# Block attention and FFN on eight cores: two units per visit, dense probabilities, three accumulators in the prologue, another load order and earlier DMA transposes

**Trace summary.** The page is one execution under the profiler, slowest core; times in us unless marked ns, Lnnn a source line. Parts: engine busy times, 40 slices in busy tenths (PEclk is TensorE's granted clock), DMA queues, the critical chain, the costliest instruction groups (busy, mean ns, idle before and its releaser), DMA issues.

```text
span 1560.1 us, 23950 instructions; the slowest of 8 cores (1551.6 to 1560.1 us)
## 1 busy us (share of the span) xinstructions
PE 1499.3 (96%) x8421; PEld 696.5 (45%) x8576; DVE 743.0 (48%) x1186; ACT 365.2 (23%) x561; POOL 221.5 (14%) x325
## 2 busy tenths in 40 slices
PE   3989999999999989999999999999999999999997
PEld 1444444444444434444444444444444444444443
DVE  1434765345553454534555255543564535555332
ACT  1552330133301333012320233102330023300110
POOL 4301113212011120121002200022000220011001
PEclk9999999999999999999999999999999999999998
DMA  9994998399742997124562355624563255513411
GB/s 151 191 173 72 142 211 169 74 177 191 169 104 60 213 211 205 46 107 144 169 176 61 129 156 162 155 69 135 173 166 108 74 176 167 164 55 123 156 46 54
DMA packets 107812, 213.95 MB, mean 137 GB/s; under 512 B 56880, under 2 KB 60976, under 8 KB 106672
## 3 DMA queue, kind: packets, MB, share of 16 engines
q0 software_dynamic: 26624, 90.19, 30.6%
q1 hardware_dynamic: 81072, 122.22, 25.5%
HBM read 222.87 MB, written 33.55 MB: 164 GB/s over the span
## 4 chain that ended last, share of the span: by engine, by line
PE 90%; DMA 7%; issue 1%; ACT 1%; DVE 1%; POOL 0%; POOLq 0%; DVEq 0%; ACTq 0%; SPq 0%
PE ps_f L621 40%; PE ps_f L637 21%; PE ps_a L516 12%; PE ps_a L494 7%; PE ps_a L575 7%; DMA ring<-wqk 3%; DMA wv_s<-wv 2%; DMA wqk_s<-ring 2%; PE ps_t L561 1%; PE ps_s L535 1%; PE ps_t L548 1%; PE ps_s L590 0%; ACT x1T L766 0%; ACT x L735 0%; DVE hT L886 0%
## 5 line engine op out<-in xcount | busy, mean ns | idle before, releaser
L621 PE MATMUL ps_f<-x1T,ring 128*128 128x512 bf16 x2991 | 678.2, 379 | 10.6 <-issue 5.8
L621 PEld LDWEIGHTS ps_f<-x1T,ring 128*128 128x128 bf16 x3072 | 293.8, 98 | 345.9 <-issue 2.6
L637 PE MATMUL ps_f<-wd_s,hT 128*128 128x512 bf16 x1505 | 334.0, 379 | 2.7 <-DVE hT L886 1.0
L876 DVE SCALAR_TENSOR_TENSOR th<-th,ps_f 128x512 f32<-128x512 f32 x192 | 132.0, 688 | 395.3 <-ACT th L777 394.8
L637 PEld LDWEIGHTS ps_f<-wd_s,hT 128*128 128x128 bf16 x1536 | 149.9, 98 | 180.4 <-issue 1.5
L777 ACT ACTIVATE th<-ps_f 128x512 f32<-128x512 f32 x192 | 114.6, 597 | 391.8 <-PE ps_f L621 391.8
L516 PE MATMUL ps_a<-xT_s,ring 128*128 128x512 bf16 x757 | 174.7, 382 | 4.6 <-DMA ring<-wqk 4.1
L886 DVE TENSOR_TENSOR hT<-th,ps_f 128x512 bf16<-128x512 f32 x192 | 132.0, 688 | 65.0 <-PE ps_f L621 62.1
L933 DVE SCALAR_TENSOR_TENSOR x<-ps_f,x 128x512 f32<-128x512 f32 x64 | 44.3, 692 | 185.4 <-PE ps_f L637 185.4
L516 PEld LDWEIGHTS ps_a<-xT_s,ring 128*128 128x128 bf16 x768 | 75.3, 98 | 96.8 <-issue 8.2
L575 PE MATMUL ps_a<-wo_s,aoT 128*128 128x512 bf16 x497 | 114.6, 379 | 2.4 <-ACT aoT L758 1.3
(11 more groups left out here) (58 smaller groups left out, 755.2 us busy)
## 6 DMA issues: line engine op xcount, KB each, us to landing
ring<-wgu_s SPq DMA_DIRECT2D x144, 512.0 KB, 3.9
ring<-wgu POOLq DMA_DIRECT2D x48, 512.0 KB, 9.5
x<-x POOLq DMA_DIRECT2D x32, 512.0 KB, 7.1
y<-x POOLq DMA_DIRECT2D x32, 512.0 KB, 3.1
ring<-wqk_s SPq DMA_DIRECT2D x32, 512.0 KB, 4.4
wgu_s<-ring SPq DMA_DIRECT2D x24, 512.0 KB, 8.9
ring<-wqk POOLq DMA_DIRECT2D x16, 512.0 KB, 10.3
xT_s<-xT POOLq DMA_DIRECT2D x7, 1024.0 KB, 12.2
```

Source lines behind the costliest of these rows:

```text
L621: i = tn.matmul(ps_f[:, b:b + 512], w[:, wi * 1024 + k * 128:wi * 1024 + (k + 1) * 128], x1T[:, k * 512:(k + 1) * 512], start=(k == 0), st ...
L637: i = tn.matmul(ps_f[:, b:b + 512], hT[:, m * 512 + l * 128:m * 512 + (l + 1) * 128], wd[:, m * E + half * 512:m * E + (half + 1) * 512], ...
L876: v.scalar_tensor_tensor(t, t, 1.0, ps_f[:, b:b + 512], ALU.add, ALU.mult).then_inc(v_st, 1)
```

**Timings so far.**

| | before |
|---|---|
| measured, median of 3 (lowest to highest) | 1559.28 us (1558.69 to 1560.6) |
| span of the profiled execution, slowest core (all cores) | 1560.1 us (1551.6 to 1560.1) |
| PE busy | 1499.3 us (96%), 8421 instructions recorded |
| DVE busy | 743.0 us (48%) |
| ACT busy | 365.2 us (23%) |
| granted TensorE clock, core 0 | 0.995 |
| HBM read / written | 222.87 MB / 33.55 MB |

**Computes.**

```python
# x: (8, 4096, 1024) f32; 16 heads of 64; blocks of L = 64 positions
qkv = x @ W_qkv.T + b_qkv                     # q, k, v; q scaled by 1/8
attn = softmax(einsum('bhnlm', qb, kb))       # only inside each block of 64
out = (attn @ vb) @ W_out.T + b_out
x = layernorm(x + out)
h = silu(x @ wg.T) * (x @ wu.T)               # 3072 hidden, int weights / 127
x = layernorm(x + h @ wd.T)
```

**Change tried.** The probabilities of two units (four heads) are kept as dense 128x1024 tiles without the zero blocks of before, and one visit handles both: one max, one subtraction, one exponential (written to `pm`), one sum, one multiplication. The scores of a pair stay 32 matmuls of 64x64 on quarters of the array; the product with the values becomes 32 matmuls of 64x64 per pair, in place of two times eight of 128 rows and 128 columns, and is written to `ps_a`. A pair needs eight transposes, not sixteen. `TDMA` goes from 4 to 2. The waits of a visit are put between the matmuls of the up product ahead of it. The prologue's projections use the three banks of `ps_f` in turn, in another order, with `x` and the first weights loaded in pieces. `wqk` is written back as bf16 from the prologue and never cast again; the gate/up tiles are cast through group 1, and half of them in group 2. Five of the twelve `wd` loads move behind the first gate/up tiles.

```diff
-TDMA = 4
+TDMA = 2
+NP = 4
 def qk_slot(c):
-    return 2 * c + 2
+    return 4 * (c // 2) + c % 2
+def s_slot(p):
+    return 4 * p + 2
+def t_slot(p):
+    return 4 * p + 6
+def o_slot(a, p):
+    if a < TDMA:
+        return (10, 14, 18, 21)[p]
+    return (6, 10, 14, 20)[p]
...
+def keep_at(c):
+    return 1 + c % 2
 def is_cast(tile):
-    return tile[1] <= keep_at(tile[0], tile[2])
+    return tile[0] == "gu" and tile[1] <= keep_at(tile[2])
...
+            sq.wait_ge(d_wo, 16 * 2)
+            for c in range(NU):
...
+                keep_qk(c)
...
-            load_xT(0)
-            load_qk(0)
+            load_x0(0)
+            load_qk0(0, d_q0)
+            load_x0(1)
+            load_qk0(1, d_k0)
+            load_x0(2)
+            load_x0(3)
             load_qk(1)
+            load_qk(2)
             load_halves(wv, wv_in, 0, d_wv)
-            load_halves(wv, wv_in, 1, d_wv)
+            load_halves(wv, wv_in, 1, d_wv1)
+            for c in range(3, NU):
+                load_qk(c)
             load_xT(1)
-            for c in range(2, NU):
-                load_qk(c)
...
+            def scores(a, p):
+                for u in range(2):
+                    w = qk_of(a, 2 * p + u)
+                    for k in range(2):
+                        for b in range(2):
+                            for h in range(2):
+                                for r in range(2):
+                                    o = (2 * k + (h ^ r)) * 128 + b * 64
+                                    to = r * 512 + u * 256 + k * 128 + b * 64
+                                    i = tn.matmul(ps_s[h * 64:h * 64 + 64, to:to + 64],
+                                                  w[r * 64:r * 64 + 64, o:o + 64],
+                                                  w[r * 64:r * 64 + 64, 512 + o:512 + o + 64],
+                                                  start=True, stop=True)
                 i.then_inc(p_s, 1)
...
+            def attend(a, p):
+                n = NP * a + p
                 o = (n % 2) * 1024
+                for u in range(2):
+                    for k in range(2):
+                        for h in range(2):
+                            for b in range(2):
+                                for r in range(2):
+                                    t = 2 * k + (h ^ r)
+                                    head = 4 * p + 2 * u + r
+                                    q = o + (4 * r + 2 * u + k) * 128 + h * 64
+                                    to = b * 512 + u * 256 + t * 64
+                                    i = tn.matmul(ps_a[r * 64:r * 64 + 64, to:to + 64],
+                                                  vt[b * 64:b * 64 + 64, t * E + head * 64:t * E + (head + 1) * 64],
+                                                  pT[b * 64:b * 64 + 64, q:q + 64],
+                                                  start=True, stop=True)
                 i.then_inc(p_o, 1)
...
+            def visit_waits(s, j, k):
...
+                if k == 0 and po is not None:
+                    wait_pT(tn, NP * a + po)
+                if k == 1 and po is not None:
+                    wait_banks(("o", a, po), 0)
...
+            queries_keys_first(0, 0)
+            queries_keys_first(0, 1)
+            queries_keys_first(0, 2)
+            first_scores(0)
+            for l in range(4):
+                values_first(0, l, 0)
+            first_transposes(0)
+            for l in range(4):
+                values_first(0, l, 1)
+            queries_keys_first(0, 3)
...
```

More of the change, by code:

```diff
@@ L29, with unit_at @@
 LNEPS = 1e-5
-TDMA = 4
+TDMA = 2
+NP = 4
 def qk_slot(c):
-    return 2 * c + 2
[L37 to L55, removed]
+    return 4 * (c // 2) + c % 2
[7 more added lines that the diff above has]
+    return (6, 10, 14, 20)[p]
+def unit_at(slot_of, n, j):
+    for c in range(n):
         if slot_of(c) == j:
@@ L58, in unit_at, with unit_of, scored_at, turned_at @@
     return None
+def unit_of(j):
+    return unit_at(qk_slot, NU, j)
+def scored_at(j):
+    return unit_at(s_slot, NP, j)
+def turned_at(a, j):
+    return unit_at(t_slot, NP, j) if a < TDMA else None
+def attended_at(a, j):
+    return unit_at(lambda p: o_slot(a, p), NP, j)
 TILES = []
@@ L103 @@
         KEPT[_t] = _n[_key]
[L106 to L109, removed]
-for _a in range(1, NS):
[L111 to L117, removed]
+_P = []
+for _a, _c in ((0, 0), (0, 1), (0, 2)):
+    _P += [("q", _a, _c), ("k", _a, _c)]
+_P += [("v", 0, _l, 0) for _l in range(4)] + [("v", 0, _l, 1) for _l in range(4)]
+for _n2 in range(3, 2 * NU):
+    _P += [("q", _n2 // NU, _n2 % NU), ("k", _n2 // NU, _n2 % NU)]
+_P += [("v", 1, _l, _h) for _l in range(4) for _h in range(2)]
+PRO = {t: i for i, t in enumerate(_P)}
+NPRO = len(_P)
+_A = [("o", 0, p) for p in range(NP)] + [("w", 0, l) for l in range(4)]
+for _a in range(1, NS):
+    for _j in range(MCH):
+        if _a > 1 and _j < 4:
+            _A += [("v", _a, _j)]
+        if attended_at(_a, _j) is not None:
+            _A += [("o", _a, attended_at(_a, _j))]
+        if _a > 1 and unit_of(_j) is not None:
+            _A += [("q", _a, unit_of(_j))]
+        if _j >= 22:
+            _A += [("w", _a, _j - 22)]
+    _A += [("w", _a, 2), ("w", _a, 3)]
 BEFORE = {t: u for u, t in zip(_A, _A[1:])}
-QK_NO = {(t[1], t[2]): i + 1 for i, t in enumerate([t for t in _A if t[0] == "q"])}
 def build_nc():
@@ L192, in build_nc @@
         d_qk = [sem("d_qk%d" % i) for i in range(NU)]
-        d_xT0 = sem("d_xT0")
+        d_x0 = [sem("d_x0%d" % i) for i in range(4)]
+        d_q0, d_k0 = sem("d_q0"), sem("d_k0")
+        d_keepq = [sem("d_keepq%d" % i) for i in range(NU)]
+        d_wv1 = sem("d_wv1")
         d_x = [sem("d_x%d" % i) for i in range(4)]
@@ L332, in _ @@
                     load(tile)
[L333 to L335 removed]
+                p = scored_at(step[2] - 2) if step else None
+                if p is not None and TDMA <= step[1] + 1 < NS:
+                    transpose_p(step[1] + 1, p)
             for l in range(4):
@@ L415, in _ @@
                 load_cast(("gu", 0, j))
-            for q in range(5):
+            for q in range(3):
                 load_wd(q)
@@ L420, in _ @@
                 add_bias(l)
-            for q in range(5, MCH // 2):
+            for q in range(3, 7):
                 load_wd(q)
@@ L426, in _ @@
                 load_cast(("gu", 0, j))
-            for l in range(3):
-                load_x(4 + l)
+                if j % 3 == 2 and 7 + (j - RING) // 3 < MCH // 2:
+                    load_wd(7 + (j - RING) // 3)
+                if j in (9, 13, 17):
+                    load_x(4 + (j - 9) // 4)
             for s in range(NS):
@@ L479, in wait_banks, with pro_bank, values_first, queries_keys_first @@
                 if kind == "v":
-                    tn.wait_ge(a_v, 8 * a + 2 * i + half + 1)
+                    tn.wait_ge(a_v, 8 * (a - 2) + 2 * i + half + 1)
                 elif kind == "q":
-                    tn.wait_ge((a_q, a_k)[half], QK_NO[a, i])
+                    tn.wait_ge((a_q, a_k)[half], NU * (a - 2) + i + 1)
+                elif kind == "o":
+                    tn.wait_ge(a_o, NU * a + 2 * i + 2)
                 else:
                     tn.wait_ge(v_r1, 2 * (4 * a + i) + half + 1)
+            def pro_bank(use):
+                n = PRO[use]
+                if n >= 3:
+                    tn.wait_ge(a_pro, n - 2)
+                return (n % 3) * 512
+            def values_first(a, l, half):
+                b = pro_bank(("v", a, l, half))
+                if a == 0 and l == 0:
+                    tn.wait_ge((d_wv, d_wv1)[half], 16)
+                for k in range(KCH):
+                    i = tn.matmul(ps_f[:, b:b + 512],
+                                  x_of(a)[:, k * 512 + l * 128:k * 512 + (l + 1) * 128],
+                                  wv[:, k * E + half * 512:k * E + (half + 1) * 512],
+                                  start=(k == 0), stop=(k == KCH - 1))
+                i.then_inc(p_pro, 1)
+            def queries_keys_first(a, c):
+                w = qk_first(c)
+                if a == 0 and c > 0:
+                    tn.wait_ge(d_qk[c], 16)
+                if a == 1 and c == 0:
+                    tn.wait_ge(d_xT, 16)
+                for wi, kind in ((0, "q"), (1, "k")):
+                    b = pro_bank((kind, a, c))
+                    if a == 0 and c == 0:
+                        tn.wait_ge((d_q0, d_k0)[wi], 16)
+                    for k in range(KCH):
+                        if a == 0 and c == 0 and wi == 0 and k % 2 == 0:
+                            tn.wait_ge(d_x0[k // 2], 16)
+                        i = tn.matmul(ps_f[:, b:b + 512],
+                                      w[:, wi * 1024 + k * 128:wi * 1024 + (k + 1) * 128],
+                                      x_of(a)[:, k * 512:(k + 1) * 512],
+                                      start=(k == 0), stop=(k == KCH - 1))
+                    i.then_inc(p_pro, 1)
             def values(a, l):
```

(195 more changed lines are left out.)

266 lines of the change are left out of this document (139 added, 127 removed).

**After the run.** The edit hardly moved the run time (-0.49%).

The changed kernel was faster, but far less than forecast. It took 1550.74 and 1553.24 us, where before took 1559.28 us in the median of five, and the ratio of its time to the time of before is 0.9951 (95% interval 0.9932 to 0.997). Three further executions are left out, because in each one die showed a lower granted clock (0.815 to 0.941, against 0.986 or more on the other die). The forecast was 1,520 us, with a range of 1,504 to 1,538.

What follows compares the result with a forecast made beforehand. PE bounds the kernel, with 1,436 of 1,559 us in unchanged dense matmuls. Transposes, values and hidden waits save 24 us, the prologue 16, and bank stalls cost 2: about 1,520 us, range 1,504 to 1,538.

Steps and rivals of the forecast that it cites:

- the waits for ring tiles in group 2: Group 2: PE's waits for ring tiles, about 4 us, stay about as they are.
- the way to the other side: Groups 1 and 2: late DMA transposes stall PE 3 us or more at 16 places, 50 us, 1,568 us; chance 0.04 slower.
- the sum: Whole kernel: 1,559 - 24 - 16 + 2, about 1,520 us.
- The visits: Attention visits: value matmuls 0.5 us in place of 0.68, scores kept at 0.5; values save 5 us in all.
- hidden waits: Attention visits: waits hidden by the change save about 0.1 us per unit, 5 us in all.
- the 10.8 us saved on transposes: Attention: transposes of 32 units, 14.4 us, become 3.6, halved or moved to the DMA in groups 2 and 3.
- The prologue: Prologue: ends at about 128 us instead of 144.60, 16 us earlier, with the first product at about 15 us.
- the DVE rows of the chain around 95 and 120 us: Prologue: waits on softmax around 95 us and on the residual at 120 us are mostly covered after the change.

**Why the prediction was right on the direction and wrong on the size.**

**The main cause: DMA transposes that land late while casts and write-backs fill the DMA.** The forecast was 1,520 us and the kernel took 1550.74 and 1553.24 us. The change lets the DMA transpose the probabilities two groups earlier, so for the first time in FFN group 1, where 24 gate/up tiles are loaded with a cast and 12 are written back. There the transposes took 10.5 to 24.0 us from issue to landing, against 3.1 to 6.7 us in the first group that had them before. PE comes for the first of them 10.7 us after its issue. In that stage PE stood still for 27.8 us, at three of the four transposes, and lost about 4 us more behind these waits, most of it at the lower clock. With PE transposing that group's probabilities again the ratio to the kernel before was 0.9808 in place of 0.9951, the stage fell from 214.7 to 189.0 us and those waits were gone. With casts and write-backs taken out of that group, and the DMA transposes left in, they landed in 3.5 to 3.8 us and the stage took 182.8 us, on every one of the eight cores.

**The step of the prediction that failed.** It said that the waits for ring tiles in group 2 "stay about as they are: fewer casts, but transposes now share the queues", had no term for waits on the transposes themselves or for group 1, and kept this mechanism only as the way to the other side, 50 us for 16 late transposes. The mechanism was real and was put in the wrong place: as a rival with a chance of 0.04 for the whole kernel, not as a term of the sum. The price per place was mis-sized too: it was put at 3 us or more in 16 places, and was 9.3 us in the mean at three. These three late transposes on the slowest core, in one group, cost 32 us with the clock. The clue was ahead: PE waited 2.0 us for a cast of `wqk` in group 2 before, which says that casts there did not come in time, and the sum had no term for a transpose among them. Counting fewer casts over the kernel was no answer either, since group 1 keeps as many: 24 before (16 gate/up and 8 query/key tiles), 24 after. Its write-backs went from 8 to 12.

The Trainium skill, in "DMA: Bandwidth & Descriptors", section "SWDGE vs HWDGE vs iDMA", says that casts can only be issued from GpSimd and plain DMA transposes only from SP or ACT, and that all of them end on the same 16 DMA engines and interleave there, whichever engine started them. Worked out from that, a transpose from SP can be slowed by casts from GpSimd, and the runs agree: with casts but no write-backs in the group the first transpose took 14.0 to 23.5 us to land over the eight cores, with neither the four took 3.4 to 4.9 us.

**What part each kind of traffic has.** With casts but no write-backs in group 1 PE's waits for transposes there were 3.4 to 12.9 us over the eight cores, with both 8.5 to 27.8. So the write-backs, which go through the transposes' own queue, add to it, above all at the fourth transpose: 6.8 to 25.3 us to landing with them, 5.5 to 10.0 without. The first was late without them too, 14.0 to 23.5 us, and on every core GpSimd had issued five DMAs within the 12 us ahead of it, casts of tiles and loads of x. Which of these two slows it is open. Whether a write-back hurts by standing ahead in the queue or by its bytes on shared engines is open as well: write-backs in another queue were not tried. Nor was another remedy, to let PE come later: where PE transposes a pair, its values are taken four gate/up steps later than where the DMA does (one step for the last pair).

**The visits: right sign, too small.** The prediction priced 32 small value matmuls at the pace of 16 in 0.25 us, 0.50 us per pair, left the scores at 0.50 and took 0.1 us per unit for hidden waits. Measured in a quiet group: 0.38 us for the values, 0.27 for the scores and 0.10 behind them per pair, in place of twice 0.34, 0.25 and 0.11. That is 0.65 us per pair and 2.6 us per group; the forecast had about 0.36 per pair and 1.5 per group. The mis-sized term is the pace. Directly behind a dense product 16 small matmuls took 0.25 us and 32 took 0.38, so sixteen cost 0.13 us and the other 0.12 us come once per run. Directly behind a run of the same size 32 took 0.27 us, without that part. The scores had paid it in every unit of before; now they follow the values directly and pay it no more, where the forecast left them as they were. The waits moved into the product ahead did not remove the 0.1 us behind a visit; it is still there, once per pair instead of twice. One more slip of the sum: the 10.8 us saved on transposes include 1.8 us for group 0's attention, which runs in the prologue and is in the prologue's 16 us too.

**The prologue: right, slightly too large.** The forecast was 128 us and 16 us of gain; it ended at 131.0 us, 13.6 earlier. The first product ran at 12.6 us (18.1 before), but its later matmuls waited 5.5 us for pieces of x, and at the first values, at 33.6 us (33.9 before), PE was only one unit of queries and keys, 3.5 us, further than before. The other 10 us came later: eight visits became four, with half the transposes, and PE's waits from 40 us to group 0 fell from 8.2 to 3.6 us. The prediction took the DVE rows of the chain around 95 and 120 us for pauses of PE. They were not: PE had other work beside them and stood idle 1.3 us at the first and 0.3 us at the second. At the second the chain runs over DVE in the changed kernel too, and PE waits the same 0.3 us.

**Group 0: not forecast.** It lost 3.7 us although it had fewer transposes. With five wd loads moved back ahead of the tiles, in the kernel that has PE transpose group 2's attention again, the group took 149.5 us in place of 156.1 (149.5 in place of 154.0 by the median of the eight cores) and the ratio went from 0.9808 to 0.9753. On its slowest core one load of a tile still came 2.4 us late there, and 48 matmuls at the start took 11.96 us, some of them at the lower clock, where 10.52 are usual. Where neither happens, the gain of the visits does show: in a run with the loads ahead but a late prologue, two cores had no wait for a tile and no slow matmul, and group 0 took 145.3 us on them, 4.2 less than the 149.5 of before.

**Group 2: right sign, too small.** It fell from 197.7 to 183.3 us. The prediction gave it 5.4 us of transposes and 1.5 of visits and left its waits for ring tiles as they were, of whose 4 us the rows that it names show 2.7. Those went, 4.9 us of them, as did the slow clock behind one (16 matmuls in 5.30 us where 3.62 are usual), and the visits gave 2.6. Here the transposes landed in 5.9 to 11.0 us, most of them inside the time they have, and PE waited 0.4 us (up to 3.4 on the other cores). On three of the eight cores group 2 had taken 190.7 us before, without that slow clock, so the fall is smaller there.

The sum of 1,520 us was thus that of a kernel without the two DMA losses: with PE transposing group 2's attention again and the wd loads ahead of the tiles, it took 1520.96 us. That agreement is in part luck: the visits gained more than said, the prologue and group 0 less, and that kernel does 3.6 us more of PE transposes than the one forecast.

**What to carry to other kernels.**

A transfer that was moved off a compute engine has a time limit: from its issue to where the consumer comes for it, 10.7 us here. Compare that with the landing times in the stage where it will run, not in the quiet stage where it runs today (3.2 us against 17.8), and above all with the stage's casts and write-backs. Moving such traffic to another stage pays only if that stage has room: here 32 us saved in one group came back as 31 us in the group ahead of it. And in an engine that issues in order, a load that waits holds all that stands behind it, even a square root of one number per partition: with a load of `wd` that waited 45 us put ahead of such a root, the prologue ended 25 us later.

**What the runs showed that was not expected.**

- A run of 64x64 matmuls on quarters of the array costs about 8 ns per matmul, and about 0.12 us more when it stands between dense products: 16 took 0.25 us there and 32 took 0.38, and 32 directly behind 32 others took 0.27. Each visit has 0.1 us behind it besides.
- PE's clock came back at the lower level, 1.2 GHz, behind waits of 10.92 and 13.43 us, and not behind one of 3.50 us: eight matmuls took 3.57, 3.29 and 1.89 us. The length of the wait does not decide it: behind one of 2.92 us in group 0, two matmuls took 1.01 us, where 0.60 is usual, and the granted clock was 0.50 from 190.0 to 193.2 us. The Trainium skill, in "TensorE: Matmul & The Clock Gate", section "What's actually happening", names these two levels and ties them to how busy the array has lately been; the trace agrees, with a granted clock of 0.94 in group 1 and 1.00 in the groups without waits.
- The DMA share hardly tells how late a transpose lands: it was 0.72 in group 1 (17.8 us median) and 0.66 in group 2 (7.7 us). What differed was the mix, 24 casts in group 1 and 12 in group 2, with 12 write-backs in each.
